# Handing the column sums to the array in each key tile: 64 columns of one unit rather than 128 columns of both units of every fourth tile

### Which function is being tuned?

```python
# x: (2, 64, 96, 96), n = 9216 positions
# layer 0 (32 inner channels)
scores = einsum('bcn,bcm->bnm', theta, phi)
att = softmax(scores, axis=-1)
y = einsum('bnm,bcm->bcn', att, g)
x = einsum('bcn,oc->bon', y, Wo) + bo + x
# layer 1 (8 channels for q and k)
attn = softmax(einsum('bnd,bdm->bnm', q, k), axis=-2)
x = einsum('bcm,bnm->bcn', v, attn) + x
```

### What was edited?

`QZ` falls from 128 to 64, and `by_array` picks one unit of each tile but the first of a third (the first half in even tiles, the second in odd ones) where it picked both units of every fourth tile. Per third, 71 units give 64 columns per quarter to the array, where 36 units gave 128.

```diff
-    QZ = BANK - QW
-    ZE = 4
+    QZ = (BANK - QW) // 2
...
         def by_array(g):
 
-            return g % (2 * T) // 2 % ZE == ZE - 1
+            t, h = divmod(g % (2 * T), 2)
+            return t > 0 and t % 2 == h
...
                 if by_array(g):
                     for q in range(4):
-                        mm = nc.tensor.matmul(ps[D * q:D * q + D, 6 + g % 2, QW:BANK], ones[:, :],
+                        mm = nc.tensor.matmul(ps[D * q:D * q + D, 6 + g % 2, QW:QW + QZ], ones[:, :],
                                               p0[:, g % P_SLOTS, (q + 1) * QW - QZ:(q + 1) * QW],
                                               start=False, stop=False, skip_group_check=True)
```

More of the change, by code:

```diff
@@ L406, in column_sums @@
                     for q in range(4):
-                        nc.tensor.matmul(ps[D * q:D * q + D, 6 + u, QW:BANK], ones[:, :],
+                        nc.tensor.matmul(ps[D * q:D * q + D, 6 + u, QW:QW + QZ], ones[:, :],
                                          psum_p[:, third % 2, u, q, QW - QZ:QW],
@@ L595, in sums_out @@
                 nc.scalar.activation(z_sb[:, :, 0:QW - QZ], ps[:, 6:8, 0:QW - QZ], ACT.Copy)
-                nc.scalar.activation(z_sb[:, :, QW - QZ:QW], ps[:, 6:8, QW:BANK], ACT.Copy).then_inc(z_copied, 1)
+                nc.scalar.activation(z_sb[:, :, QW - QZ:QW], ps[:, 6:8, QW:QW + QZ], ACT.Copy).then_inc(z_copied, 1)
             for g in range(B_UNITS):
```

### Where does the old version spend its time?

One profiled execution on the slowest core, in us unless ns is written; L12 is line 12 of the kernel. 1 busy time (PEld: TensorE's weight loads), 2 busy tenths in 40 slices (PEclk: granted clock), 3 DMA queues, 4 the chain that ended last, 5 costly groups with the idle time before them and its releaser, 6 DMA issues.

```text
span 1964.6 us, 27510 instructions; the slowest of 8 cores (1962.2 to 1964.6 us)
## 1 busy us (share of the span) xinstructions
PE 1781.1 (91%) x10236; PEld 892.3 (45%) x10236; DVE 1888.2 (96%) x2181; ACT 1741.3 (89%) x2261; POOL 228.9 (12%) x369
## 2 busy tenths in 40 slices
PE   7999999989999999999999997888888888888887
PEld 3666666654444444444444453333333333333333
DVE  7999999999999999999999989999999999999998
ACT  5888888978888888888888869999999999999998
POOL 6111111130000000000000012111111111111111
PEclk8999999999999999999999999999999999999999
DMA  2000000000000000000000020000000000000000
GB/s 59 1 1 1 1 1 1 1 1 2 1 1 1 1 1 1 2 1 1 1 1 1 1 49 1 1 1 1 1 1 1 1 1 0 1 1 1 0 1 13
DMA packets 2655, 7.69 MB, mean 4 GB/s; under 512 B 424, under 2 KB 696, under 8 KB 2456
## 3 DMA queue, kind: packets, MB, share of 16 engines
q1 hardware_dynamic: 2520, 5.93, 1.2%
HBM read 2.90 MB, written 0.59 MB: 2 GB/s over the span
## 4 chain that ended last, share of the span: by engine, by line
DVE 30%; PE 13%; ACT 5%; issue 4%; DVEq 0%; ACTq 0%
DVE stat L754 28%; PE ps L382 5%; PE ps L391 5%; ACT ps L664 4%; ACT p_third L664 1%; PE ps L481 1%; DVE stat L786 1%; DVE stat L792 1%; DVE stat L828 1%; DVE z_sb L723 1%; PE ps L526 0%; PE ps L396 0%; ACT p L611 0%; PE ps L466 0%; PE ps L423 0%
## 5 line engine op out<-in xcount | busy, mean ns | idle before, releaser
L754 DVE TENSOR_REDUCE stat<-ps 128x1 f32<-128x1024 f32 x648 | 747.1, 1215 | 11.1 <-PE ps L481 10.9
L611 ACT ACTIVATE p<-ps 128x1536 f32<-128x1536 f32 x432 | 604.6, 1451 | 96.5 <-PE ps L382 90.5
L742 DVE TENSOR_TENSOR psum_p<-p,psum_p 128x1536 f32<-128x1536 f32 (+1 forms) x426 | 661.7, 1617 | 21.0 <-ACT p L611 19.1
L481 PE MATMUL ps<-psd,th 128*128 128x512 f32 x1296 | 470.7, 447 | 140.9 <-ACT ps L664 64.0
L664 ACT ACTIVATE ps<-ps,stat 128x1024 f32<-128x1024 f32 x432 | 470.2, 1088 | 17.3 <-DVE stat L754 17.2
L711 DVE CUSTOM_DVE_ANT_1 absd<-ps,absd 128x920 f32<-128x920 f32 (+1 forms) x360 | 381.7, 1115 | 11.9 <-PE ps L331 10.5
L382 PE MATMUL ps<-th,ph 128*128 128x512 f32 x1296 | 375.2, 422 | 4.5 <-ACT p L611 3.0
L331 PE MATMUL ps<-psd,th 128*128 128x460 f32 (+1 forms) x1440 | 377.1, 400 | 1.5 <-DVE part L711 0.7
L481 PEld LDWEIGHTS ps<-psd,th 128*128 128x128 f32 x1296 | 195.0, 188 | 397.8 <-ACT ps L664 229.6
L569 ACT ACTIVATE absd<-ps 128x920 f32<-128x920 f32 (+1 forms) x360 | 322.7, 940 | 26.3 <-PE ps L331 11.5
L391 PE MATMUL ps<-p,gT 128*32 128x384 f32 x3456 | 335.3, 494 | 2.8 <-ACT z_sb L596 2.0
(11 more groups left out here) (86 smaller groups left out, 647.7 us busy)
## 6 DMA issues: line engine op xcount, KB each, us to landing
x_sb<-x SPq DMA_DIRECT2D x9, 256.0 KB, 7.1
psd<-qk SPq DMA_DIRECT2D x6, 192.0 KB, 2.9
th<-qk SPq DMA_DIRECT2D x1, 576.0 KB, 6.7
w<-wpack SPq DMA_DIRECT2D x1, 531.0 KB, 3.8
out<-x_sb SPq DMA_DIRECT2D x2, 256.0 KB, 2.1
th<-qk SPq DMA_DIRECT2D x1, 384.0 KB, 4.6
th<-qk SPq DMA_DIRECT2D x1, 192.0 KB, 3.5
th<-nmT SPq DMA_DIRECT2D x6, 12.0 KB
```

The source lines that it names most:

```text
L481: mm = nc.tensor.matmul(buffer(r)[:, c, :], th[:, t * 128:(t + 1) * 128], psd[:, at:at + BANK], start=True, stop=True)
L611: nc.scalar.activation(p0[:, g % P_SLOTS, :], unit(g).rearrange("p a n -> p (a n)"), ACT.Exp)\
L742: nc.vector.tensor_tensor(total, mine, total, ALU.add).then_inc(p_summed, 1)
L754: nc.vector.tensor_reduce(stat[:, t % 2, NM + j:NM + j + 1], buffer(r).rearrange("p a n -> p (a n)"), AX.X, ALU.max, negate=True).then_inc ...
```

### How fast was the old version?

| | |
|---|---|
| profiled execution | 1966.43 us |
| span of its slowest core (5) | 1964.6 us |
| granted TensorE clock, all cores | 0.990 to 0.997 |
| busy share TensorE, VectorE, ScalarE | 91%, 96%, 89% |
| second pass (445 to 1145 us): busy TensorE, VectorE, ScalarE | 694.07, 677.91, 604.04 us |
| adds into `psum_p` (L742), all 426 | 661.7 us busy, 21.0 us idle before them |

### What did the forecast say?

VectorE's adds in the second pass were taken as the limit, unchanged at 12.95 us per four tiles. From the profiled 1966.43 us, some idle time saved and some array time lost gave 1964 us, range 1946 to 1986.

### Faster or slower?

Faster: a run takes 0.6% less time than it did.

The changed kernel took 1961.31 us (median of 13 runs, lowest 1956.03) against 1973.06 us for the kernel before (13 runs, lowest 1965.84). The ratio is 0.994, 95% interval 0.9917 to 0.9964: faster by 0.6%, inside 2%. The ratio leaves out the slow executions, four of the changed kernel (2062.92 to 2096.54 us, with a granted clock of 0.87 to 0.91 on one die) and those of the kernel before. The profiled execution took 1963.47 us; its slowest core has a span of 1961.7 us, the seven others 1951.1 to 1955.0.

What follows compares the result with a forecast made beforehand.

Steps and rivals of the forecast that it cites:

- VectorE's idle time: Second pass, ahead of VectorE's adds: a steadier rhythm could save part of it, at most about 20 us of 700 us.
- VectorE still the limit: Second pass: VectorE's adds need 12.95 us per four tiles, unchanged, against 12.65 us before for the TensorE-ScalarE loop.
- The array's term: TensorE's twice as many, half-width column sums: each pair takes 3.16 us if cost halves with columns, under VectorE's 3.24.
- The way to slower: TensorE's 64-column sums cost as much as 128: 3.31 us per pair, 16 us more, about 1982 us; slower 0.05.

### Why was the prediction right in its time and wrong in its mechanism?

**The time.** 1964 us was forecast, within 2%, range 1946 to 1986; 1961.31 us was measured, ratio 0.994. That the two lie so close is luck: the forecast took a little of VectorE's idle time off, and the gain came from elsewhere.

**The main cause.** The gain comes from where TensorE's column sums fall, not from VectorE. TensorE and ScalarE run through the key tiles in two interleaved rounds, one through the odd tiles and one through the even ones: TensorE makes the scores of a tile, ScalarE their exponentials, the second scores of the next tile wait for these, and only behind them come the first tile's products and column sums, and then the scores of the tile after the next. Before, all column sums lay in every fourth tile and so always in the same round. There a round took 6.61 us with them and 6.16 us without; one period of four tiles took 12.80 us, and the other round had to wait (ScalarE idle 0.81 us once per period, until the late scores came). Now both rounds carry the same, 6.28 us each, and the period is 12.57 us. With 18 such periods in each of three thirds that is 54 x 0.23 = 12 us. The pass became 10 us shorter (696.0 to 686.0 us, mean over the cores). On core 6, whose granted clock stayed at 1.00 for the whole pass after the change, it became 12.4 us shorter (695.9 to 683.5 us). On the six cores that took 686.4 to 687.2 us the clock fell for a moment where one third follows another (last section); whether that is all of the difference wasn't tested.

Four runs show the cause. With the array's part of the change alone the pass took 685.3 and 686.7 us on the cores with a granted clock of 0.99 to 1.00. With VectorE's part alone it took 695.6 and 696.5 us. The other two keep the old total of 128-column sums, but of one unit in two tiles of four rather than of both units in one. In every odd tile, so still all in one round, they gained nothing (696.9 and 697.0 us); in two neighbouring tiles, one for each round, they gained 7.4 us of the 10 (mean 688.6 us).

**The step that failed: "VectorE still the limit".** The prediction added up the durations of the adds, 6 x 1752 + 2 x 1217 ns = 12.95 us for four tiles, put that above the 12.65 us of the array's loop, and so made VectorE the limit. The durations came as forecast (1486 ns for the new add of 1280 columns, 1485 forecast). But a period took 12.80 us before and 12.57 us after, less than that sum, so it is no floor. Adds that follow each other overlap. Two of them on core 0 before took 3.42 us where two durations make 3.50, and a 1280-column add followed by a whole one took 3.15 us after:

```profile
682.47 3.42 DVE L742 TENSOR_TENSOR psum_p<-p,psum_p 128x1536 f32<-128x1536 f32 x2
```
```profile
680.02 3.15 DVE L742 TENSOR_TENSOR psum_p<-p,psum_p 128x1280 f32<-128x1280 f32 x2
```

With a last duration of 1.75 us taken off, a whole add takes 1.67 us from start to start and a 1280-column one 1.40; on core 0 no add of the pass follows faster. So a tile needs 3.07 us of VectorE, and it gets 3.14. Before, four tiles needed 6 x 1.67 + 2 x 1.13 = 12.28 us (1.13 us is the shortest way from a 1024-column add to the next), and got 12.80. The page of the kernel before had said so: 426 adds at a mean of 1617 ns make 688.8 us, and their busy time was 661.7 us.

```profile
L742 DVE TENSOR_TENSOR psum_p<-p,psum_p 128x1536 f32<-128x1536 f32 (+1 forms) x426 | 661.7, 1617 | 21.0 <-ACT p L611 19.1
```

The Trainium skill ("VectorE: DVE Perf Modes", section "The DRAIN you can't avoid") says that the next operation doesn't start until the pipe is empty, unless it is one that isn't held, which starts earlier; the trace agrees with the second half, since these adds overlap by 0.08 us.

**The idle time read as what could be gained.** The prediction gave the gain as part of VectorE's idle time, at most about 20 us. The idle time fell, 21.0 to 6.4 us, but it followed the array and set nothing: with one unit's sums in every odd tile it was 7.6 us and the pass as long as before, and with the array's part alone 14.2 us and the pass as short as after. Nor does a full VectorE tell of a limit: after the change it is busy for 199.99 of 200 us on core 0 (690 to 890 us), because the durations of a tile's two adds, 1.75 + 1.49 = 3.24 us, cover the 3.14 us that it takes, though 3.07 us would do.

**The array's term came near by two errors that cancel.** The forecast for a pair was 3.02 us plus a quarter of 0.57 us, 3.16 us, if the cost of a column sum halves with its columns; 3.14 to 3.15 us was measured, and the cost did halve (0.12 us for 64 columns of a unit, 0.45 us for 128 of two). But 3.02 us is too low for a plain pair: pairs without column sums took 3.01, 3.03 or 3.15 us by their place in the two rounds, 3.08 us by half a plain round of 6.16 us. And the column sums add less than 0.14 us, since a round of two pairs holds those of only one: half of 0.12 us, as an estimate from these numbers, which makes 3.14. The prediction's sum for the kernel before, 3 x 3.02 + 3.59 = 12.65 us, took three plain pairs as equal; with 12.80 us for the period the loss of the old placing would have been in sight.

**The way to slower** (64 columns as dear as 128; 216 pairs x 0.07 us, which is 15 us and not the 16 given) didn't come: the stretch in which TensorE makes a pair's products and column sums grew from 1.42 us without sums to 1.54, not to the 1.64 that half of the old 0.45 us would make.

**Why neighbouring tiles gave more than half, and not all.** With one unit's sums in each of two neighbouring tiles of four about half of the gain was expected; it was 0.16 us of the 0.23 us per period, and 7.4 of the 10 us of the pass, about seven tenths by either. By the rounds alone it should be all: each round then carries 0.22 us of column sums in a period, as it now carries 2 x 0.12. What is missing shows in the timeline of core 0 of that kernel:

```profile
565.06 1.23 PEld L383 LDWEIGHTS ps<-th,ph 128*128 128x128 f32 x6 [0.62 <-issue]
...
566.06 2.80 ACT L612 ACTIVATE p<-ps 128x1536 f32<-128x1536 f32 x2 [0.47 <-PE ps L383]
...
568.29 1.25 PEld L383 LDWEIGHTS ps<-th,ph 128*128 128x128 f32 x6 [0.20 <-issue]
...
569.32 2.80 ACT L612 ACTIVATE p<-ps 128x1536 f32<-128x1536 f32 x2 [0.46 <-PE ps L383]
```

In two of the four pairs the weights of all six score multiplies load in a row: the second scores follow the first with no wait for exponentials, because the column sums just ahead have made the first scores late, and ScalarE idles for 0.46 to 0.47 us. There TensorE's own row of work sets the pace, and a column sum right behind another is paid in full. In the changed kernel the second scores of each of the five pairs from 560 to 574 us wait for exponentials (0.16 to 0.19 us). No run tests this last reading by itself.

### What carries over to other kernels?

Where two engines hand buffers to each other in turn with two buffers between them, look for the rounds: follow one start through the waits until the same step is reached again, and see which units share a round. Here extra work cost least when every round carried the same; a lump of column sums that always fell in one of two rounds lengthened that round in full while the other waited, and half the lump twice as often in the same round gained nothing. Before an engine is named the limit by its durations, compare their sum with its busy time: where the sum is larger, instructions overlap and the floor is lower.

### What did the runs show of the hardware?

A lower granted clock of TensorE went with a pass 22 us longer in one and the same run. With the array's part of the change alone, core 6 ran the stretch at 1.00 of the clock and took 685.3 us from first to last add; core 0 ran it at a mean of 0.95 and took 707.7 us (444.9 to 1152.6), with VectorE idle 30.7 us ahead of its adds instead of 14.2. The 0.95 is no steady level: the granted clock of core 0 was 0.81 from 449 to 611 us and 1.00 from there to 943 us, in the same loop. The two cores in that run (length of the stretch, then for TensorE, its weight loads, VectorE, ScalarE and GpSimd busy time and instructions, then the granted clock, DMA share and GB/s):

```profile
450.00:1130.00 680.00, 674.12 (x6448) 336.78 (x6447) 667.72 (x436) 599.24 (x432) 0.00 (x0) 1.00 0.01 1
```
```profile
450.00:1130.00 680.00, 674.74 (x6230) 339.50 (x6229) 649.01 (x421) 579.24 (x419) 0.00 (x0) 0.95 0.01 1
```

VectorE and ScalarE do less in the same stretch at the lower clock (649.01 and 579.24 us busy against 667.72 and 599.24), which agrees with the array's loop setting the pace.

After the change the clock fell to half for a moment at a change of third, on some cores and not on others. TensorE waits there (1.23 and 0.44 us for exponentials, from 688.3 to 690.9 us on core 0), and from 692 to 695 us core 0 has a granted clock of 0.50, the lower of the two levels (1.2 GHz), while TensorE is busy without a break; core 6 has the same waits and stays at 1.00. The two cores, the columns as above:

```profile
692.00:695.00 3.00, 3.00 (x25) 1.06 (x25) 3.00 (x3) 1.72 (x2) 0.00 (x0) 0.50 0.00 0
```
```profile
692.00:695.00 3.00, 3.00 (x34) 1.67 (x30) 3.00 (x3) 2.49 (x2) 0.00 (x0) 1.00 0.00 0
```

Core 0 has a second such stretch at 924 to 927 us; its pass took 687.2 us against 683.5 on core 6. What decides whether the clock falls isn't shown.
